# Row 1's expert weights on ScalarE's DMA queue, half of row 1's first layer ahead of row 0's down matmuls, and new orders on VectorE

## The chip, the cores and the metric

The kernel runs on one core of one Trainium2 chip. The metric is the device time of one launch in microseconds. TensorE's clock was granted in full (1.00) throughout the profiled execution.

## What is computed

The reference takes x (8 rows, each 256 positions of 128 features) and one vector of 8 routing scores per row, and computes two layers in sequence:

```python
expert = jnp.argmax(cond_8, axis=-1)                        # layer 0: one expert per row
up   = einsum('bsd,bhd->bsh', x, W_up[expert])   + b_up     # h = 256
gate = einsum('bsd,bhd->bsh', x, W_gate[expert]) + b_gate
x = x + einsum('bsh,bdh->bsd', silu(up) * gate, W_down[expert]) + b_down

# layer 1: the two best experts of 8 by softmax weight, and one shared MLP, i = 512
mlp(x, g, u, d) = (gelu(x @ g) * (x @ u)) @ d
x = x + sum_k mix[b, k] * mlp(x, *skill[sel[b, k]]) + mlp(x, *shared)
```

## The kernel before

**Tiling.** Everything is transposed: the partitions hold features, the free dimension holds the 256 positions of a row. Layer 0 of a row has 2 chunks (C0) of 128 hidden features. Layer 1 of a row has 12 chunks of hidden features (3 MLPs of 4 chunks), taken two at a time: 6 steps. Its matmuls run as three passes in float32r: each operand is split into a rounded part (`_hi`) and the rest (`_lo`), and `product3` issues hi·hi, lo·hi and hi·lo. ScalarE rounds the weights (`round_...`), GpSimd mostly subtracts to give the rest (`rest_...`). The layer 0 of rows 0 and 1 is done in plain float32 straight from the loaded weights (`up0_first`, `gate0_first_rows`, `down0_first`), two instructions for each 128x128 by 128x256 product; rows 2 to 7 go through the split too.

**Queues.** Each engine runs its own list, written out by hand, with semaphores between them. SyncE (`block.sync`) issues nearly all loads on its DMA queue: it reads the expert's number from `top_i` into a register (`value_load`, L269, L278, L286) and issues the load. Its order at the start is w0 of row 0 (`load0(0)`), first third of the shared weights, w0 of row 1 (`load0(1)`, L298), second third, then `load1_first` (half of the gate and up weights of row 0's first expert, the last third of the shared weights, the rest of that expert), x of rows 2 and 3, w0 of row 2, and so on. ScalarE issues only the load of x for rows 0 and 1 (L415). `routed` tells that `top_i` is there.

**TensorE's order at the start** (L877 to L886):

```python
keep_warm(WARM)          # 11 matmuls of zeros
up0_first(0); gate0_first_rows(0)
down0_first(0)           # waits for h0_done, VectorE's products
up0_first(1); gate0_first_rows(1)
up1(0, 0, 0, first=True); up1(1, 0, 1)
layer1(0, first=True)    # per step s: up1(s+2), [down0_first(1) at s=0], down1(s), [up0(2) at s=1]
```

After the matmuls of row 0's down come x1 (`residual0`, L635), its rounding and rest (L640, L644), and `up1`, which needs them. Each step's `h` is made by VectorE (`product`, L655 and L659), rounded by ScalarE (`round_h`, L478), its rest taken by VectorE (`rest_h`, L671), and used by TensorE (`down1`). In the loop VectorE does `product(s+1)` ahead of `rest_h(s)`.

**Tiles for h.** `slot(n)` gives step n (counted over all rows, n = 6b + s) one of three ring tiles, and a fourth tile `h1_hi_apart`/`h1_lo_apart`, placed in another part of SBUF ahead of a pad, for the n in `APART` = (5, 11, 23, 35). These are called kick tiles here.

Of the kernel before, what the change touches and what calls it, by code (L numbers as in the profile page):

```python
# [21 lines left out]
E, TOP_K = 8, 2  # L22
H0, H1 = 256, 512
P = 128
C0, C1 = H0 // P, H1 // P
# [19 lines left out]
STEPS = MLPS * C1 // HALF  # L45
H_RING = 3
W0_RING = 4
GATE_RING = 2
UP_RING = 3
LAG = 2  # L50
APART = (5, 11, 23, 35)
AHEAD = 2
assert STEPS % H_RING == 0 and STEPS % GATE_RING == 0 and STEPS % UP_RING == 0

# [14 lines left out]
def program(nc, x_t, cond, w0_packed, w1_packed, shared_packed, out_t):  # L69
    ctx = ExitStack()  # L70
    with ctx:
# [14 lines left out]
        top_i = sb("top_i", [B, E], U32)  # L86
# [60 lines left out]
        def raw0(b):  # L147
            return w0_raw[b % W0_RING]
# [40 lines left out]
        routed = sem("routed")  # L189
# [49 lines left out]
        def x_piece(n):  # L239

            lo, hi = X_PIECES[n]
            return x_t[lo * S * P:hi * S * P].rearrange("(p s) -> p s", p=P)

        def chunk(t, c):
            return t[:, c * S:(c + 1) * S]

# [3 lines left out]
        @block.sync  # L250
        def _(sp):
            sp.dma_start(route_sb[:, :], cond.rearrange("(b e) -> b e", e=E)).then_inc(route_loaded, 16)
            sp.dma_start(cond_sb[:, :, :].rearrange("p b e -> p (b e)"),
                         cond.partition_broadcast(P)).then_inc(cond_loaded, 16)

            def load_shared(n):
                lo, hi = SHARED_PIECES[n]
                sp.dma_start(w1_raw[0][0][:, lo:hi], shared_packed[:, lo:hi]).then_inc(shared_loaded[n], 16)

            def load_x(n):  # L260
                lo, hi = X_PIECES[n]
                sp.dma_start(x[:, lo * S:hi * S], x_piece(n)).then_inc(x_loaded[n], 16)

            def load0(b):

                sp.wait_ge(routed, 1)
                if b >= W0_RING:
                    sp.wait_ge(x1_done, b - W0_RING + 1)
                expert = sp.value_load(top_i[b:b + 1, 0:1], min_val=0, max_val=E - 1)  # L269
                raw, w = raw0(b), w0_packed[bass.ds(expert, 1), :, :].rearrange("e p n -> (e p) n")  # L270
                sp.dma_start(raw[:, :], w).then_inc(w0_loaded[b % W0_RING], 16)

            def load1(b, k):

                sp.wait_ge(routed, 1)
                if b >= 2:
                    sp.wait_ge(w1_split[k][1], b - 1)
                expert = sp.value_load(top_i[b:b + 1, k - 1:k], min_val=0, max_val=E - 1)  # L278
                sp.dma_start(w1_raw[k][b % 2][:, :],
                             w1_packed[bass.ds(expert, 1), :, :].rearrange("e p n -> (e p) n")  # L280
                             ).then_inc(w1_loaded[k][b % 2], 16)

            def load1_first():

                sp.wait_ge(routed, 1)
                expert = sp.value_load(top_i[0:1, 0:1], min_val=0, max_val=E - 1)  # L286
                w, cut = w1_packed[bass.ds(expert, 1), :, :].rearrange("e p n -> (e p) n"), DOWN1 // 2
                sp.dma_start(w1_raw[1][0][:, 0:cut], w[:, 0:cut]).then_inc(w1_first_loaded, 16)
                load_shared(2)
                sp.dma_start(w1_raw[1][0][:, cut:W1], w[:, cut:W1]).then_inc(w1_loaded[1][0], 16)  # L290

            def store(b):
                sp.wait_ge(y_done, b + 1)
                sp.dma_start(out_t[b, :, :], row(x, b)).then_inc(stored, 16)

            load0(0)
            load_shared(0)
            load0(1)  # L298
            load_shared(1)
            load1_first()  # L300
            load_x(1)
            load0(AHEAD)
            load1(0, 2)
            load_x(2)
            load1(1, 1)
            load0(AHEAD + 1)
            load1(1, 2)
            for b in range(B):
                if b + 2 < B:
                    load1(b + 2, 1)  # L310
                if b:
                    store(b - 1)
                if b + 2 < B:
                    load1(b + 2, 2)
                if b + 2 + AHEAD < B:
                    load0(b + 2 + AHEAD)
            store(B - 1)
            sp.wait_ge(stored, 16 * B)
# [94 lines left out]
        @block.scalar  # L413
        def _(act):
            act.dma_start(x[:, 0:AHEAD * S], x_piece(0)).then_inc(x_loaded[0], 16)  # L415

            def round_x(b):
                for n in (1, 2):
# [129 lines left out]
        def _(dve):  # L548
# [55 lines left out]
            def silu(b):  # L604
                if b != AHEAD:
                    dve.wait_ge(sigmoid0_done, b - (b > AHEAD))
                for c in range(C0):
                    ins = nc.vector.scalar_tensor_tensor(chunk(silu0[b == 1], c), up0_at(b, c), bias0(b, c),
                                                         chunk(sigmoid0, c), ALU.add, ALU.mult)
                ins.then_inc(silu0_done, 1)  # L610

            def product0(b):

                if b:
                    dve.wait_ge(silu0_done, b)
                if b >= AHEAD:
                    dve.wait_ge(gate0_ready, b - AHEAD + 1)
                for c in range(C0):
                    if b < AHEAD:
                        dve.wait_ge(gate0_first, b * C0 + c + 1)  # L620
                    if b == 0:
                        dve.wait_ge(silu0_first, c + 1)
                    nc.vector.scalar_tensor_tensor(chunk(h0_at(b), c), gate0_at(b, c), bias0(b, C0 + c),
                                                   chunk(silu0[b == 1], c),
                                                   ALU.add, ALU.mult).then_inc(h0_done, 1)
# [41 lines left out]
            def rest_h(n, s, parts=1):  # L667
                r = slot(n)
                for i, cols in enumerate(split(parts)):
                    dve.wait_ge(h_hi_done, n + 1 + i)  # L670
                    nc.vector.tensor_tensor(h_lo[r][:, cols], h_at(s, parts)[:, cols], h_hi[r][:, cols].bitcast(F32),  # L671
                                            ALU.subtract).then_inc(h_lo_done, 1)
# [5 lines left out]
            def layer1(b, odd, first=False, residual=True, with0=True, last=False):  # L678

                for s in range(STEPS):  # L680
                    if last and s == STEPS - 2:
                        rest_h(b * STEPS + s, s)
                        product(b * STEPS + s + 1, b, s + 1, HALF)
                    elif last and s == STEPS - 1:
                        rest_h(b * STEPS + s, s, HALF)
                    else:
                        if s < STEPS - 1:
                            product(b * STEPS + s + 1, b, s + 1)
                        else:
                            product((b + 1) * STEPS, b + 1, 0)  # L690
                        rest_h(b * STEPS + s, s)
                    if first and s == 0:
                        rest_x(AHEAD)
                    if s == 0 and not first:
                        residual1(b - 1)
                    if residual:
                        if s == (X_HI_AT if first else RESIDUAL_AT):
                            residual0(b + 1)
                    if first and s == TANH_AT:
                        sigmoid(AHEAD)  # L700
                        silu(AHEAD)
                    if with0:
                        if s == SILU_AT and not first:
                            silu(b + AHEAD)
                        if s == PRODUCT_AT:
                            product0(b + AHEAD)
                        if s == REST_AT:
                            rest_h0(b + AHEAD)
# [7 lines left out]
            rest_x1(0)  # L716
            rest_shared(1)
            silu(1)
            product0(1)
            product(0, 0, 0)  # L720
            layer1(0, 0, first=True)
            for b in range(1, B):
                layer1(b, b % 2, residual=b < B - 1, with0=b + AHEAD < B, last=b == B - 1)
# [4 lines left out]
        def _(pe):  # L728
# [17 lines left out]
                    cols = slice(at + P, at + 2 * P)  # L746
                    product3(chunk(bank, 1), w_hi[:, cols], w_lo[:, cols], m_hi, m_lo, True, True).then_inc(ready, 1)

            def up0_first(b):

                pe.wait_ge(w0_loaded[b], 16)
                for c in range(C0):
                    cols = slice(UP0 + c * P, UP0 + (c + 1) * P)
                    last = nc.tensor.matmul(up0_at(b, c), raw0(b)[:, cols], row(x, b), start=True, stop=True)  # L754
                    if b == 0:
                        last.then_inc(up0_first_ready, 1)
                if b:
                    last.then_inc(up0_ready, 1)

            def gate0_first_rows(b):  # L760
# [116 lines left out]
            pe.wait_ge(x_loaded[0], 16)  # L877
            up0_first(0)
            gate0_first_rows(0)
            down0_first(0)  # L880
            up0_first(1)
            gate0_first_rows(1)
            up1(0, 0, 0, first=True)
            up1(1, 0, 1)
# [48 lines left out]
```

## Time and profile before

| | |
|---|---|
| median of 3 runs | 128.58 us (128.52 to 128.94) |
| the profiled execution: device time, span | 128.72 us, 126.8 us |
| TensorE matmul busy | 122.1 us (96%), 1007 instructions |
| ScalarE, VectorE, GpSimd busy | 100.3, 90.4, 87.2 us |
| HBM | 17.62 MB read, 1.05 MB written |

The device time of the profiled execution has 1.9 us around its span (start and end of the launch). Times inside the profile count from the span's start. A matmul's row has its start and its modelled duration; consecutive matmuls overlap, so the pace is read from the distances of their starts.

### The profile page before, as it was taken

To read this page: it belongs to the slowest core of one execution; us is meant where nothing else is said; L and a number is where in the kernel's file an instruction comes from. 1 tells how busy PE (TensorE), PEld (TensorE's weight loads), DVE (VectorE), ACT (ScalarE), POOL (GpSimd) and SP (SyncE) were. 2 spreads that over 40 slices of the span, in tenths; PEclk is the share of its full clock that TensorE was granted. 3 is DMA by queue.
4 is the path that set the end of the run, shared out by engine and by line. 5 is a ranking of instruction groups with operands and counts; after the bars stand their busy time and mean duration, and the time that the engine had idled before them with its cause. 6 is when DMAs were issued, how large, how long until landed. Compare 5 with 4: busy or idle time off the path is not lost.

```text
span 126.8 us, 2832 instructions
## 1 busy us (share of the span) xinstructions
PE 122.1 (96%) x1007; PEld 119.0 (94%) x1007; DVE 90.4 (71%) x178; ACT 100.3 (79%) x187; POOL 87.2 (69%) x76
## 2 busy tenths in 40 slices
PE   4989999999999999999999999999999999999991
PEld 4758999999999999999999999999999999999991
DVE  3545984998639975698639975699639975758591
ACT  4479899988769976998779976998769965985660
POOL 0014989999887995699586995599666971597000
DMA  2599999386396028700683029400690010001001
GB/s 90 178 267 334 421 416 379 95 289 244 90 348 230 2 46 307 312 3 0 232 298 137 0 37 336 172 0 0 180 346 17 5 45 1 0 0 41 5 0 41
DMA packets 5790, 18.85 MB, mean 149 GB/s; under 512 B 784, under 2 KB 1808, under 8 KB 5776
## 3 DMA queue, kind: packets, MB, share of 16 engines
q1 hardware_dynamic: 5632, 18.41, 41.9%
q10 hardware_dynamic: 144, 0.26, 0.7%
q8 instruction: 8, 0.13, 0.4%
q14 instruction: 6, 0.05, 0.1%
HBM read 17.62 MB, written 1.05 MB: 147 GB/s over the span
## 4 chain that ended last, share of the span: by engine, by line
PE 91%; DMA 4%; DVE 1%; ACT 1%; SPq 1%; issue 1%; ACTq 0%
PE up_ps L732 11%; PE up_ps L735 11%; PE up_ps L731 11%; PE gate_ps L731 10%; PE gate_ps L732 10%; PE gate_ps L735 10%; PE out_ps L731 9%; PE out_ps L735 9%; PE out_ps L732 9%; DMA w_raw<-w 3%; PE up_ps L754 1%; DMA route_sb<-cond 1%; PE out_ps L773 1%; PE up_ps L773 1%; PE gate_ps L763 1%; ACT silu L450 1%
## 5 line engine op out<-in xcount | busy, mean ns | idle before, releaser
L341 POOL TENSOR_TENSOR w_lo<-w_raw,w_hi 128x512 fp32r<-128x512 f32 (+1 forms) x31 | 56.5, 1849 | 10.8 <-ACT w_hi L442 10.6
L655 DVE SCALAR_TENSOR_TENSOR up_ps<-gelu_h,mix,up_ps 128x512 f32<-128x512 f32 x31 | 23.4, 754 | 23.6 <-PE up_ps L735 22.1
L471 ACT ACTIVATE gelu_h<-gate_ps 128x512 f32<-128x512 f32 (+1 forms) x49 | 28.8, 591 | 10.8 <-PE gate_ps L735 10.5
L731 PE MATMUL gate_ps<-x_hi,w_hi 128*128 128x256 f32 x107 | 29.7, 278 | 0.0
L735 PE MATMUL gate_ps<-x_lo,w_hi 128*128 128x256 f32 x107 | 29.6, 277 | 0.0
L732 PE MATMUL gate_ps<-x_hi,w_lo 128*128 128x256 f32 x107 | 29.6, 277 | 0.0
L731 PE MATMUL up_ps<-x_hi,w_hi 128*128 128x256 f32 x107 | 29.6, 277 | 0.0
L732 PE MATMUL up_ps<-x_hi,w_lo 128*128 128x256 f32 x107 | 29.6, 277 | 0.0
L735 PE MATMUL up_ps<-x_lo,w_hi 128*128 128x256 f32 x107 | 29.6, 277 | 0.0
L671 DVE TENSOR_TENSOR h_lo<-up_ps,h_hi 128x512 fp32r<-128x512 f32 x43 | 29.4, 684 | 0.1
L442 ACT CAST w_hi<-w_raw 128x512 fp32r<-128x512 f32 (+1 forms) x31 | 26.0, 844 | 2.1 <-PE out_ps L735 2.1
L478 ACT CAST h_hi<-up_ps 128x512 fp32r<-128x512 f32 x43 | 25.1, 583 | 1.0 <-DVE up_ps L659 0.6
L731 PE MATMUL out_ps<-h_hi,w_hi 128*128 128x256 f32 x88 | 24.6, 280 | 0.0
L735 PE MATMUL out_ps<-h_lo,w_hi 128*128 128x256 f32 x88 | 24.5, 278 | 0.0
L732 PE MATMUL out_ps<-h_hi,w_lo 128*128 128x256 f32 x88 | 24.3, 276 | 0.0
L731 PEld LDWEIGHTS gate_ps<-x_hi,w_hi 128*128 128x128 f32 x107 | 20.1, 188 | 0.0
L735 PEld LDWEIGHTS up_ps<-x_lo,w_hi 128*128 128x128 f32 x107 | 20.1, 188 | 0.0
L735 PEld LDWEIGHTS gate_ps<-x_lo,w_hi 128*128 128x128 f32 x107 | 20.1, 188 | 0.0
L731 PEld LDWEIGHTS up_ps<-x_hi,w_hi 128*128 128x128 f32 x107 | 20.1, 188 | 0.0
L732 PEld LDWEIGHTS gate_ps<-x_hi,w_lo 128*128 128x128 f32 x107 | 20.1, 188 | 0.0
L732 PEld LDWEIGHTS up_ps<-x_hi,w_lo 128*128 128x128 f32 x107 | 20.1, 188 | 0.0
L731 PEld LDWEIGHTS out_ps<-h_hi,w_hi 128*128 128x128 f32 x88 | 16.5, 188 | 0.3 <-DVE h_lo L671 0.2
(102 smaller groups left out, 194.0 us busy)
## 6 DMA issues: line engine op xcount, KB each, us to landing
w_raw<-w SPq DMA_DIRECT2D x15, 768.0 KB, 5.7
w_raw<-w SPq DMA_DIRECT2D x8, 386.5 KB, 5.6
out_t<-x SPq DMA_DIRECT2D x8, 128.0 KB, 4.6
w_raw<-shared SPq DMA_DIRECT2D x3, 256.0 KB, 5.1
w_raw<-w SPq DMA_DIRECT2D x1, 512.0 KB, 5.8
x<-x_t SPq DMA_DIRECT2D x1, 512.0 KB, 7.5
x<-x_t ACTq DMA_DIRECT2D x1, 256.0 KB, 2.6
w_raw<-w SPq DMA_DIRECT2D x1, 256.0 KB, 4.8
```

The source lines that it names most:

```text
L341: nc.gpsimd.tensor_tensor(w1_lo[k][:, lo:hi], w1_raw[k][odd][:, lo:hi], w1_hi[k][:, lo:hi].bitcast(F32), ALU.subtract).then_inc(w1_split[k ...
L442: nc.scalar.copy(w1_hi[k][:, lo:hi], w1_raw[k][odd][:, lo:hi]).then_inc(w1_hi_done, 1)
L450: nc.scalar.activation(chunk(silu0[b], c), up0_at(b, c), ACT.Silu, bias=bias0(b, c)).then_inc(silu0_first, 1)
L471: nc.scalar.activation(gelu_h[s % H_RING][:, cols], gate1_ps[s % GATE_RING][:, cols], ACT.Gelu_apprx_tanh).then_inc(gelu_done, 1)
L478: nc.scalar.copy(h_hi[slot(n)][:, cols], h_at(s, parts)[:, cols]).then_inc(h_hi_done, 1)
L655: ins = nc.vector.scalar_tensor_tensor(h_at(s, parts)[:, cols], gelu_h[r][:, cols], mix[:, bass.ds(b * TOP_K + k - 1, 1)], up, ALU.mult, A ...
L671: nc.vector.tensor_tensor(h_lo[r][:, cols], h_at(s, parts)[:, cols], h_hi[r][:, cols].bitcast(F32), ALU.subtract).then_inc(h_lo_done, 1)
L731: nc.tensor.matmul(out, w_hi, m_hi, start=start, stop=False)
L732: nc.tensor.matmul(out, w_lo, m_hi, start=False, stop=False)
L735: return nc.tensor.matmul(out, w_hi, m_lo, start=False, stop=stop)
L754: last = nc.tensor.matmul(up0_at(b, c), raw0(b)[:, cols], row(x, b), start=True, stop=True)
L773: last = nc.tensor.matmul(out0_at(b), raw0(b)[:, cols], chunk(h0_at(b), c), start=c == 0, stop=c == C0 - 1)
```

## The change

1. SyncE no longer loads w0 of row 1; ScalarE waits for `routed`, reads row 1's expert from `top_i` and issues that load on its own queue, right behind x.
2. SyncE reads row 0's first expert once (`first`) and uses it for w0 and for `load1_first`; so one read of a register and one DMA issue with its read leave its start sequence.
3. TensorE: after row 0's gate matmuls it waits for ScalarE's silu of row 0's first chunk (which reads the PSUM half that is written next), does the first of the two up chunks of row 1, and then row 0's down; the second chunk of row 1 follows.
4. VectorE: `product(0, 0, 0)` goes ahead of `product0(1)`; in steps 0 and 3 of row 0, `rest_h(s)` goes ahead of `product(s+1)`.
5. `APART` goes from (5, 11, 23, 35) to (0, 3, 11, 23, 35): kick tiles for steps n = 0 and 3 and no longer for n = 5.

```diff
-APART = (5, 11, 23, 35)
+APART = (0, 3, 11, 23, 35)
...
+        def w0_of(expert):
+            return w0_packed[bass.ds(expert, 1), :, :].rearrange("e p n -> (e p) n")
...
+            def expert_of(b, k):
                 sp.wait_ge(routed, 1)
+                return sp.value_load(top_i[b:b + 1, k:k + 1], min_val=0, max_val=E - 1)
+            def load0(b, expert=None):
                 if b >= W0_RING:
                     sp.wait_ge(x1_done, b - W0_RING + 1)
-                expert = sp.value_load(top_i[b:b + 1, 0:1], min_val=0, max_val=E - 1)
...
+                sp.dma_start(raw0(b)[:, :], w0_of(expert if b == 0 else expert_of(b, 0))
+                             ).then_inc(w0_loaded[b % W0_RING], 16)
...
-            load0(0)
+            first = expert_of(0, 0)
+            load0(0, first)
             load_shared(0)
-            load0(1)
             load_shared(1)
-            load1_first()
+            load1_first(first)
...
             act.dma_start(x[:, 0:AHEAD * S], x_piece(0)).then_inc(x_loaded[0], 16)
+            act.wait_ge(routed, 1)
+            second = act.value_load(top_i[1:2, 0:1], min_val=0, max_val=E - 1)
+            act.dma_start(raw0(1)[:, :], w0_of(second)).then_inc(w0_loaded[1], 16)
...
                     elif last and s == STEPS - 1:
                         rest_h(b * STEPS + s, s, HALF)
+                    elif first and s in (0, SILU_AT):
+                        rest_h(b * STEPS + s, s)
+                        product(b * STEPS + s + 1, b, s + 1)
...
             silu(1)
+            product(0, 0, 0)
             product0(1)
-            product(0, 0, 0)
...
-            def up0_first(b):
+            def up0_first(b, chunks=range(C0)):
                 pe.wait_ge(w0_loaded[b], 16)
-                for c in range(C0):
+                for c in chunks:
...
-                if b:
+                if b and chunks[-1] == C0 - 1:
                     last.then_inc(up0_ready, 1)
...
             gate0_first_rows(0)
+            pe.wait_ge(silu0_first, 1)
+            up0_first(1, range(1))
             down0_first(0)
-            up0_first(1)
+            up0_first(1, range(1, C0))
             gate0_first_rows(1)
```

## Rows read from the trace of the kernel before

**Rows 1.** The chain that ended last, in order of time: start, us, what.

```profile
0.73 1.35 DMA route_sb<-cond
2.55 0.47 SPq L269
3.50 3.21 DMA w_raw<-w
```

**Rows 2.** Timeline of TensorE's matmuls at the start: start, us, line, tiles, count, [idle before].

```profile
8.22 0.59 PE L763 MATMUL up_ps<-x,w_raw 128*128 128x256 f32 x2
9.04 1.13 PE L773 MATMUL out_ps<-h_first,w_raw 128*128 128x256 f32 x4 [0.22 <-DVE h_first L623]
10.01 1.06 PE L754 MATMUL up_ps<-x,w_raw 128*128 128x256 f32 x4
11.88 0.28 PE L742 MATMUL gate_ps<-x_hi,w_lo 128*128 128x256 f32 x1
```

**Rows 3.** Timeline of TensorE's matmuls from 17 us: two stalls and two kicks.

```profile
16.98 0.28 PE L732 MATMUL out_ps<-h_hi,w_lo 128*128 128x256 f32 x1
...
20.99 0.28 PE L735 MATMUL gate_ps<-x_lo,w_hi 128*128 128x256 f32 x1
...
21.33 0.28 PE L732 MATMUL gate_ps<-x_hi,w_lo 128*128 128x256 f32 x1
...
21.69 0.28 PE L732 MATMUL gate_ps<-x_hi,w_lo 128*128 128x256 f32 x1
...
24.52 0.28 PE L735 MATMUL up_ps<-x_lo,w_hi 128*128 128x256 f32 x1
...
25.04 0.28 PE L732 MATMUL out_ps<-h_hi,w_lo 128*128 128x256 f32 x1
...
29.16 0.28 PE L731 MATMUL out_ps<-h_hi_apart,w_hi 128*128 128x256 f32 x1
...
43.49 0.28 PE L731 MATMUL out_ps<-h_hi_apart,w_hi 128*128 128x256 f32 x1
```

**Rows 4.** Busy time in one stretch: us, PE, PEld, DVE, ACT, POOL, clock, DMA, GB/s.

```profile
6.00:6.50 0.50, 0.50 (x2) 0.00 (x0) 0.43 (x3) 0.50 (x1) 0.00 (x0) 1.00 1.22 381
```

**Rows 5.** DMA issues of the first 6 us: KB each, us from issue to landing.

```profile
x<-x_t ACTq DMA_DIRECT2D x1, 256.0 KB, 2.6
cond_sb<-cond SPq DMA_DIRECT2D x1, 32.0 KB, 2.8
...
w_raw<-w SPq DMA_DIRECT2D x1, 386.5 KB, 4.8
```

**Rows 6.** Timeline of the two queues' issues in the same stretch.

```profile
0.72 0.38 ACTq L415 DMA_DIRECT2D x<-x_t  x1
1.20 0.37 SPq L253 DMA_DIRECT2D cond_sb<-cond  x1
...
5.08 0.34 SPq L271 DMA_DIRECT2D w_raw<-w  x1
```

**Rows 7.** Timeline of GpSimd: its only two waits from 12 to 28 us.

```profile
12.16 0.62 POOL L368 TENSOR_SCALAR sigmoid<-tanh 128x512 f32<-128x512 f32 x1 [1.67 <-DVE w_lo L575]
...
18.65 2.40 POOL L341 TENSOR_TENSOR w_lo<-w_raw,w_hi 128x1024 fp32r<-128x1024 f32 x1 [0.43 <-ACT w_hi L442]
```

**Rows 8.** Timeline of ScalarE in row 0.

```profile
15.25 0.59 ACT L478 CAST h_hi<-up_ps 128x512 fp32r<-128x512 f32 x1 [0.56 <-DVE up_ps L659]
...
17.51 1.59 ACT L442 CAST w_hi<-w_raw 128x1024 fp32r<-128x1024 f32 x2
```

**Rows 9.** Timeline of VectorE in row 0.

```profile
13.73 0.88 DVE L623 SCALAR_TENSOR_TENSOR h_first<-gate_ps,w_raw,silu 128x256 f32<-128x256 f32 x2
14.53 1.28 DVE L659 TENSOR_TENSOR up_ps<-gelu_h,up_ps 128x512 f32<-128x512 f32 x2
...
23.42 0.75 DVE L655 SCALAR_TENSOR_TENSOR up_ps<-gelu_h,mix,up_ps 128x512 f32<-128x512 f32 x1
24.07 0.69 DVE L671 TENSOR_TENSOR h_lo<-up_ps,h_hi 128x512 fp32r<-128x512 f32 x1
```

More of the change, by code:

```diff
@@ L262, in load_x @@
                 sp.dma_start(x[:, lo * S:hi * S], x_piece(n)).then_inc(x_loaded[n], 16)
-            def load0(b):
+            def expert_of(b, k):
                 sp.wait_ge(routed, 1)
+                return sp.value_load(top_i[b:b + 1, k:k + 1], min_val=0, max_val=E - 1)
+            def load0(b, expert=None):
                 if b >= W0_RING:
                     sp.wait_ge(x1_done, b - W0_RING + 1)
-                expert = sp.value_load(top_i[b:b + 1, 0:1], min_val=0, max_val=E - 1)
-                raw, w = raw0(b), w0_packed[bass.ds(expert, 1), :, :].rearrange("e p n -> (e p) n")
-                sp.dma_start(raw[:, :], w).then_inc(w0_loaded[b % W0_RING], 16)
+                sp.dma_start(raw0(b)[:, :], w0_of(expert if b == 0 else expert_of(b, 0))
+                             ).then_inc(w0_loaded[b % W0_RING], 16)
             def load1(b, k):
-                sp.wait_ge(routed, 1)
                 if b >= 2:
                     sp.wait_ge(w1_split[k][1], b - 1)
-                expert = sp.value_load(top_i[b:b + 1, k - 1:k], min_val=0, max_val=E - 1)
+                expert = expert_of(b, k - 1)
                 sp.dma_start(w1_raw[k][b % 2][:, :],
@@ L281, in load1, with load1_first @@
                              ).then_inc(w1_loaded[k][b % 2], 16)
-            def load1_first():
-                sp.wait_ge(routed, 1)
-                expert = sp.value_load(top_i[0:1, 0:1], min_val=0, max_val=E - 1)
+            def load1_first(expert):
                 w, cut = w1_packed[bass.ds(expert, 1), :, :].rearrange("e p n -> (e p) n"), DOWN1 // 2
```

## The prediction

> **What bounds the kernel now.** I read the page's engine table, then the chain of waits, then TensorE's timeline. TensorE is busy 96% of the span, and the chain has three parts. First comes routing and the first weights: the scores land at 2.08, the expert's number is read from 2.55, the load of w0 of row 0 is issued at 3.50 and lands 3.21 us later, at 6.71 [rows 1]. Then come row 0's first matmuls with small stalls, and from 11.88 on matmuls back to back to 124 us with two more stalls. So three things can move the time: when w0 of row 0 lands, the stalls of TensorE, and the pace of its matmuls. All else is cover.
>
> The stalls: a plain float32 instruction takes 0.216 us (0.43 for the two from 8.22) [rows 2]. Row 0's gate ends its issue at 8.65 and row 0's down starts at 9.04, so 0.39 us are empty, and the four down instructions take 0.97 instead of 0.86 because the second chunk's product is just late. With the late start of the very first (0.08) and 0.03 at 10.01, the stretch from 6.85 holds 4.92 us for 20 instructions that need 4.32: 0.60 us empty. From 20.99 to 21.33 two steps take 0.34 where 0.235 is the pace: 0.10 lost. From 24.52 to 25.04 two steps take 0.52 where 0.227 is: 0.29 lost [rows 3].
>
> The pace: from 16.98 to 20.99 there are 34 steps, 117.8 ns each; from 21.69 to 24.52 there are 25, 113.2 ns each. The short stall at 21.1 left the fast pace, the one at 24.8 the slow one. It stays slow for 34 steps until the kick tile at 29.16, and from there to the next kick at 43.49 it is 126 steps in 14.33 us, 113.7 with the kick's own slow steps (some 8 at 120 ns) in it [rows 3]. So a kick ends in the fast pace whether the pace before it was slow or fast, in each of the four places (the later three look like 43.49), and a stall may end in either.
>
> **The change, part by part.**
>
> 1. *w0 of row 1 from ScalarE.* It is now issued at 5.08 and takes 4.8 us, so it lands at 9.88, and TensorE's 10.01 start waits for it [rows 2, 5, 6]. ScalarE is idle then; its read and issue should take what SyncE's do, 0.95 us from 2.55 to 3.50 [rows 1]. The Exp table and the softmax may come 0.2 us later; the 1.5 us before VectorE's first product cover that. The load no longer has 256 KB of shared weights ahead of it, which at 381 GB/s [rows 4] are 0.67 us. So it lands between 7.7 (right behind w0 of row 0, 386.5 KB at that rate, 1.0 us after 6.71) and 9.2 (9.88 less 0.67, with all the delays it had). I take 8.7, nearer to its own row than to the ideal, since the other transfers of this stretch also trail their rate. SyncE saves a read and an issue, 1.1 us, and one more read later. I cost that at nothing: the DMA engines are working through what was issued before (share 1.22), so earlier issues queue; if it did help, ScalarE's casts would come earlier.
>
> 2. *Does w0 of row 0 land later?* This is the price that no row gives. Both transfers share the same 16 DMA engines. Lower bound 0; upper bound 1.0 us if they share evenly (386.5 KB more at 381 GB/s). The nearest rows: x is issued by ScalarE at 0.72 and lands at 3.3, and 32 KB of scores are issued by SyncE at 1.20 and land only at 4.0, after 2.8 us [rows 5, 6], where the 0.2 KB of scores needed 1.35 [rows 1]. The later transfer waited for the earlier, and did not share with it. I take 0, since SyncE's issue should be as early as ScalarE's, and keep 1.0 for the range. The Trainium skill ("DMA: Bandwidth & Descriptors", Queues, rings and completion order) says that each DMA engine goes round the queues and switches only after a whole packet; with packets of a few rows each this would be even sharing, and the sum below would lose up to 1.0 us. By that rule the scores should have come in between x; the trace speaks against it as far as one pair of transfers can.
>
> 3. *Half of row 1's up ahead of row 0's down.* Its two instructions, 0.43 us, fit the 0.39 hole. Landing at 8.7, they run from 8.8 to 9.23; the down follows without its inner wait, 9.23 to 10.10 (before: to 10.01); then 6 instead of 8 instructions, 1.30, and layer 1 starts at 11.40 instead of 11.77: 0.37 earlier. With a landing by 8.6 it is 0.52, with 9.2 it is 0.10 later. Silu's wait costs nothing (done by 8.1). x1, its rounding and rest then come 0.1 later, and still before TensorE asks.
>
> 4. *Product ahead of row 1's product.* ScalarE waited 0.56 us for the product that ran from 14.53, behind `product0(1)` at 13.73 [rows 8, 9]. Now the product starts at 13.7, the wait goes, and the casts behind it, up to the one at 17.51, come some 0.5 earlier. GpSimd waited 0.43 for that cast at 18.65; else it has no gap since 12.16, and its operation of 2.40 us ends at 21.06, just when TensorE's stall ends [rows 3, 7]. So GpSimd releases TensorE 0.43 less 0.1 earlier, at 20.75; TensorE arrives at 20.63 to 20.75. The stall of 0.10 is nearly gone and the 0.37 survive: 0.40 by then. What is late next is GpSimd itself; if it started later, all would wait for it. In step 0 the rest ahead of the product delays `product(1)` by some 0.6 us, to a rounding that now has more room; I cost it at nothing. `product0(1)` ends 0.5 later, by 15.2, and is asked for at 15.6.
>
> 5. *Rest ahead of product in step 3.* The stall at 24.52 ends with the rest of h at 24.07 plus 0.69, which stood behind a product from 23.42 [rows 3, 9]. Swapped, it starts 0.65 earlier: the stall of 0.29 goes. The product moves behind by 0.6; ScalarE wants it at 24.65, and it is done 24.8 on the old scale: hardly late, and the use of it is a step away.
>
> 6. *Kick tiles.* The kick at n = 3 comes 4.3 us ahead of n = 5's: 34 steps at 4.6 ns less, 0.15. n = 0's kick saves up to 0.15 before 21, but there GpSimd sets the time; and if the rest of a stall leaves the slow pace until n = 3, 25 steps now fast cost 0.11. I take 0.10 as the net of all.
>
> **Sum.** 0.40 + 0.29 + 0.10 = 0.79 us less; since three covers are thin (GpSimd's list, the product of step 3, w0's landing), I take a fifth off: 0.6. The profiled execution took 128.72 (span 126.8 and 1.9 around), 0.14 above the median of 128.58. So 128.1 on its scale and 128.0 on the median's. Nothing after row 0 changes: TensorE has no stall there to win.
>
> **The rivals.**
>
> *A. Landing at its worst, still in order.* w0 of row 1 at 9.2 holds the down behind it: TensorE 0.10 later, x1 0.6 later, GpSimd's release 0.43 earlier and 0.6 later. About 0.15 lost at 21, then 0.29 and 0.10 won: 128.35. For it: its own landing of 9.88; against: those delays need not repeat.
>
> *B. Even sharing.* Each of the 16 DMA engines takes turns between the two queues within the transfers, and w0 of row 0 lands 0.5 to 1.0 later; all of part 1 to 3 shifts with it, while w0 of row 1 is there in time. At 0.75: 0.52 - 0.75 = 0.23 lost, 0.39 won, 128.4; at 1.0 it is 128.6. For it: both loads go through the same engines and are issued together; against: the scores' landing. The round-robin rule of the Trainium skill's page above would be this case.
>
> *C. Slower: ScalarE issues first.* If its read is done a tenth of a microsecond ahead, w0 of row 1 is served first everywhere, and w0 of row 0 lands like the second in line, 1.0 to 2.5 later (7.7 to 9.2). The whole start chain hangs on it, TensorE and GpSimd alike. The gains are 0.52 + 0.39 = 0.91 here, so it decides from a delay of 0.9; at the likely 1.5 it gives 129.2. For it: both read the same tile on the same semaphore; against: no row shows ScalarE to be quicker.
>
> *D. The change does not do what it says.* The kick at n = 0 or 3 leaves the slow pace, or GpSimd holds TensorE at 21 as before: 0.3 to 0.4 less, 128.2.
>
> **Chances.** Forecast 0.50, A 0.10, B 0.15, C 0.15, D 0.10. A measurement of this kernel can tell 0.3%, 0.39 us, from no change. The forecast's own range is 127.65 to 128.25. Faster by more: nine tenths of the forecast's cases, some of D and B, 0.54; slower: most of C and a little of B, 0.15; the rest, 0.31, within. The range goes from 127.6 (landing by 8.6, all parts in full: 0.52 + 0.10 + 0.29 + 0.15 less, with a little off) to 128.95, which leaves out the longer half of C and little else.
>
> **What the profile would show.** Right: w0 of row 0 landing at 6.7 and of row 1 before 8.8; the down of row 0 starting at 9.1 to 9.3; the first layer 1 matmul 0.4 earlier; no wait of ScalarE before L478; no gap before n = 3's down, and 113 ns steps from there. Wrong: a first matmul at 7.3 or later (B, C), a gap between 8.65 and the down (A), a gap at 20.7 of more than 0.2 (GpSimd), or 118 ns steps after 25.5.

## The result and the profile after

The changed kernel takes 130.45 us, median of 4 runs (129.48 to 131.38); the kernel before, beside it, 128.61 (128.52 to 128.94). The ratio is 1.0135 [1.0077, 1.0193]: 1.35% slower, where 128.0 was forecast and the range ended at 128.95. The four times stand in two pairs: 129.48 and 129.62 with TensorE's granted clock at 1.00, 131.29 and 131.38 with a mean of 0.987 and 0.986. The profiled execution is one of the upper pair (131.29 us, span 129.4). Here and below, a run more than 1.5% above the fastest of its kernel is left out of the ratio, though not of the median; that is so for two of e2's six runs (131.98 and 132.84).

The page of the changed kernel: the span, TensorE's clock and what the DMA engines moved, in 40 slices of 3.2 us.

```profile
span 129.4 us, 2832 instructions
...
PEclk9986999999999999999999999999999999999999
...
GB/s 88 117 403 408 415 417 192 5 228 273 118 185 323 144 0 189 358 107 0 60 369 225 0 5 267 251 11 0 92 358 84 3 43 3 0 0 41 0 5 41
```

The span grew by 2.6 us, and all the difference is made in the first 14 of them: the clock dips in the third and fourth slice only. Then two transfers of the chain of waits at the start, to be read beside the first and the last line of [rows 1]:

```profile
0.73 1.54 DMA route_sb<-cond
3.69 4.60 DMA w_raw<-w
```

The load of w0 of row 0 takes 4.60 us instead of 3.21. (The scores' own landing is 0.19 later here; e5's profile has 1.58, the others 1.33 to 1.35, so this is of the execution and not of the change.) Who was beside it? The timeline of all engines at the issue, and the DMA issues from 3 to 6 us with the KB of each and the time to landing:

```profile
3.64 0.38 ACTq L421 DMA_DIRECT2D w_raw<-w  x1
3.69 0.34 SPq L276 DMA_DIRECT2D w_raw<-w  x1
```

```profile
w_raw<-w ACTq DMA_DIRECT2D x1, 386.5 KB, 4.5
w_raw<-w SPq DMA_DIRECT2D x1, 386.5 KB, 4.6
```

ScalarE issues row 1's load 0.05 us ahead of SyncE's, and the two land nearly together, at 8.12 and 8.29. From 6 to 7 us the DMA queues' rows are these (q1 is SyncE's, q10 ScalarE's; packets, MB, share of 16 engines):

```profile
q1 hardware_dynamic: 67, 0.21, 51.1%
q10 hardware_dynamic: 66, 0.20, 50.3%
```

67 packets of the one and 66 of the other: each load gets half. The rows of 3,092 bytes that the records hold go on in this way from 6.0 us until ScalarE's load runs out (31 and 32 in the first half microsecond, 36 and 34 in the second).

Before 6.0 the split is not even: from 4.0 to 6.0 us it is 42 rows of ScalarE's load and 18 of SyncE's (58 and 29 in e2 below), so the load that was issued first by 0.05 us also starts first. That the engines take turns between the loads, and are not split between them, shows in the landings. The trace keeps the sixteen increments that a load gives to its semaphore as it lands: those of ScalarE's load come at 7.57 to 8.12, those of SyncE's at 7.76 to 8.29, and none of either comes early. In the kernel before, w0 of row 0 alone has them at 5.99 to 6.71.

Windows of the changed kernel (stretch, length, busy share and count of PE, PEld, DVE, ACT, POOL, then PEclk, DMA share, GB/s):

```profile
4.50:5.00 0.50, 0.50 (x3) 0.40 (x2) 0.47 (x6) 0.50 (x1) 0.00 (x0) 1.00 1.07 93
5.00:5.50 0.50, 0.50 (x3) 0.36 (x3) 0.03 (x1) 0.49 (x2) 0.00 (x0) 1.00 0.61 124
5.50:6.00 0.50, 0.50 (x3) 0.14 (x1) 0.34 (x2) 0.48 (x2) 0.00 (x0) 1.00 0.63 155
...
8.00:9.00 1.00, 0.57 (x2) 0.52 (x3) 0.00 (x0) 0.00 (x0) 0.00 (x0) 0.81 1.04 397
9.00:10.00 1.00, 1.00 (x4) 0.82 (x3) 0.00 (x0) 0.46 (x1) 0.00 (x0) 0.50 1.06 399
...
11.00:12.00 1.00, 1.00 (x4) 0.82 (x3) 0.48 (x1) 0.98 (x2) 0.61 (x1) 0.50 1.03 395
12.00:13.00 1.00, 1.00 (x6) 0.87 (x6) 0.48 (x1) 0.99 (x3) 0.84 (x2) 0.98 1.06 411
```

Two things are to be seen in the windows. The first 1.5 us of the pair of loads move 93, 124 and 155 GB/s; the kernel before has, in the same stretches,

```profile
4.50:5.00 0.50, 0.50 (x3) 0.41 (x2) 0.42 (x4) 0.01 (x1) 0.00 (x0) 1.00 0.77 155
5.00:5.50 0.50, 0.50 (x2) 0.41 (x2) 0.22 (x1) 0.48 (x2) 0.00 (x0) 1.00 0.81 291
5.50:6.00 0.50, 0.50 (x2) 0.36 (x2) 0.40 (x4) 0.50 (x1) 0.00 (x0) 1.00 1.02 358
```

155, 291 and 358. And from 9 to 12 us TensorE is busy throughout at a granted clock of 0.50, that is 1.2 instead of 2.4 GHz (the clock is at 1.00 until 8.6 and at 0.50 from there to 12.0). TensorE's timeline (start, us, line, tiles, count, [idle before]), which answers to [rows 2]:

```profile
8.43 1.01 PE L763 MATMUL up_ps<-x,w_raw 128*128 128x256 f32 x2 [2.36 <-DMA w_raw<-w]
9.23 1.06 PE L763 MATMUL gate_ps<-x,w_raw 128*128 128x256 f32 x2
...
11.79 0.72 PE L763 MATMUL up_ps<-x,w_raw 128*128 128x256 f32 x2
12.35 1.03 PE L782 MATMUL out_ps<-h_first,w_raw 128*128 128x256 f32 x4
...
14.32 0.47 PE L750 MATMUL gate_ps<-x_hi,w_hi 128*128 128x256 f32 x1
```

The warm-up matmuls end at 6.07, and 2.36 us of nothing follow. Not all of that is the load's: in the profile of the kernel before the same eleven matmuls end at 6.57, in e1's at 5.81 and in e2's at 6.68. Then two plain float32 instructions take 0.86 us (9.23 to 10.09) where they took 0.43 [rows 2]. From the first matmul to the first of layer 1 it is 5.89 us (8.43 to 14.32) against 4.73 before (6.85 to 11.58), although the hole ahead of the down is filled, as meant (11.79, 12.35).

The whole path can be read from when TensorE starts the same matmul in each kernel. The numbers are microseconds later (+) or earlier (-) than before; the columns are the first matmul, the first of layer 1, four on the way, and the last. The heads give the start before. (The prediction's 11.77 for layer 1 is where the last plain instruction ends by the pace; the first row of layer 1 stands at 11.58.)

| kernel | 6.85 | 11.58 | 19.46 | 25.39 | 32.38 | 35.78 | 123.90 |
|---|---|---|---|---|---|---|---|
| after | +1.58 | +2.74 | +2.74 | +2.39 | +2.22 | +2.56 | +2.56 |
| e1 orders, kicks | -0.08 | -0.09 | -0.13 | -0.60 | -0.77 | -0.64 | -0.65 |
| e2 load alone | +1.52 | +1.49 | +1.49 | +1.53 | +1.38 | +1.38 | +1.37 |
| e3 more warm-up | +1.32 | +0.85 | +0.88 | +0.60 | +0.43 | +0.65 | +0.65 |
| e4 SyncE issues it | -0.11 | +0.60 | +0.91 | +0.55 | +0.39 | +0.74 | +0.74 |
| e5 kicks alone | +0.31 | +0.28 | +0.19 | +0.34 | +0.17 | +0.21 | +0.21 |
| e6 orders alone | -0.10 | -0.13 | -0.34 | -0.61 | -0.76 | -0.42 | -0.42 |
| e7 issued later | +0.03 | +4.11 | +3.92 | +3.44 | +3.27 | +3.43 | +3.43 |
| e8 old loads | +0.06 | +0.91 | +0.91 | +0.56 | +0.39 | +0.71 | +0.72 |
| e9 warm, no half | +1.59 | +1.47 | +1.28 | +0.80 | +0.63 | +0.88 | +1.19 |
| e10 w0 in two | -0.52 | -0.42 | +0.44 | +0.34 | +0.31 | +0.44 | +0.76 |

So the loss of after is 1.58 before the first matmul and 1.16 in row 0 and 1's layer 0; the orders give 0.35 back by 25.39. Another 0.17 comes back by 32.38, but e2 and e6, which keep the old kick tiles, gain 0.15 in that stretch too, so it is not shown to be the kicks'. From 32.38 to 35.78 0.34 is lost again. (e5 starts 0.31 late because the scores landed late in its profiled execution.)

### The profile page after: what moved, and what is told of

Read it like the earlier page. It is cut to its first block, busy times and chain, and to the rows that moved or that the text cites. A ratio compares the mean times of both kernels' runs of the same rounds, so it can differ in the third digit from the quotient of the medians.

```text
span 129.4 us, 2832 instructions
## 1 busy us (share of the span) xinstructions
PE 122.8 (95%) x1007; PEld 119.8 (93%) x1007; DVE 90.4 (70%) x178; ACT 100.5 (78%) x187; POOL 87.1 (67%) x76
## 4 chain that ended last, share of the span: by engine, by line
PE 73%; POOL 16%; DMA 5%; DVE 2%; issue 1%; SPq 1%
POOL w_lo L344 9%; PE up_ps L740 9%; PE up_ps L744 8%; PE up_ps L741 8%; PE gate_ps L744 8%; PE gate_ps L740 8%; PE gate_ps L741 8%; PE out_ps L744 7%; PE out_ps L740 7%; PE out_ps L741 7%; DMA w_raw<-w 4%; POOL w_lo L332 2%; POOL w_lo L350 2%; DMA route_sb<-cond 1%; PE up_ps L763 1%
## 5 line engine op out<-in xcount | busy, mean ns | idle before, releaser
L677 DVE TENSOR_TENSOR h_lo<-up_ps,h_hi 128x512 fp32r<-128x512 f32 x42 | 28.7, 684 | 0.1
L484 ACT CAST h_hi<-up_ps 128x512 fp32r<-128x512 f32 x42 | 24.5, 582 | 0.5 <-DVE up_ps L661 0.4
L744 PE MATMUL out_ps<-h_lo,w_hi 128*128 128x256 f32 x86 | 23.9, 278 | 0.0
L741 PE MATMUL out_ps<-h_hi,w_lo 128*128 128x256 f32 x86 | 23.7, 276 | 0.0
L740 PE MATMUL out_ps<-h_hi,w_hi 128*128 128x256 f32 x86 | 23.7, 276 | 0.0
L744 PEld LDWEIGHTS out_ps<-h_lo,w_hi 128*128 128x128 f32 x86 | 16.1, 188 | 0.1
## 6 DMA issues: line engine op xcount, KB each, us to landing
w_raw<-w SPq DMA_DIRECT2D x7, 386.5 KB, 6.2
out_t<-x SPq DMA_DIRECT2D x8, 128.0 KB, 4.5
w_raw<-w ACTq DMA_DIRECT2D x1, 386.5 KB, 4.5
```

Source lines behind the costliest of these rows:

```text
L484: nc.scalar.copy(h_hi[slot(n)][:, cols], h_at(s, parts)[:, cols]).then_inc(h_hi_done, 1)
L740: nc.tensor.matmul(out, w_hi, m_hi, start=start, stop=False)
L741: nc.tensor.matmul(out, w_lo, m_hi, start=False, stop=False)
L744: return nc.tensor.matmul(out, w_hi, m_lo, start=False, stop=stop)
```

## The experiments

**The theories.** First: the two queues share the DMA engines evenly, so the urgent load is delayed by the other one, and the gap that it leaves lets TensorE's clock fall; the rest of the change brings what was forecast. Rivals: ScalarE's load is not the cause, but what else the change does at the start (the half of row 1's up that holds row 0's down, the table load of ScalarE that now comes later), or the new orders and kick tiles cost time themselves.

**e1: orders and kick tiles, old loads, no half ahead.** The kernel before with parts 4 and 5 of the change:

```diff
-APART = (5, 11, 23, 35)
+APART = (0, 3, 11, 23, 35)
...
+                    elif first and s in (0, SILU_AT):
+                        rest_h(b * STEPS + s, s)
+                        product(b * STEPS + s + 1, b, s + 1)
...
+            product(0, 0, 0)
             product0(1)
-            product(0, 0, 0)
```

> Parts 4 and 5 alone on the kernel before (orders of VectorE, kick tiles; both loads of w0 stay on SyncE, no half of row 1's up ahead). Theory 1 (the loss of the whole change is the load on the second queue, and the forecast of parts 4 and 5 holds): 0.10 (the stall at 21.1) + 0.29 (the stall at 24.5) + 0.10 to 0.15 (kick) = 0.4 to 0.5 us less than before, about 128.1. Theory 2 (the orders or the kicks cost something too): 128.6 or more, with a new stall of TensorE in the first 30 us.

Measured: 128.20 us (128.08 to 128.38, 6 runs), before 128.80; ratio 0.9958 [0.9942, 0.9974]. This version is faster than both kernels, by 0.4% against the one before. The stall that was at 24.52 [rows 3] is gone; TensorE's timeline of e1 goes from the last up matmul into the kick without a gap:

```profile
24.20 0.28 PE L738 MATMUL up_ps<-x_lo,w_hi 128*128 128x256 f32 x1
24.32 0.28 PE L734 MATMUL out_ps<-h_hi_apart,w_hi 128*128 128x256 f32 x1
```

**e2: the load alone.** The changed kernel without the half ahead, the orders and the kick tiles; only w0 of row 1 on ScalarE's queue and the one register read less remain.

```diff
-APART = (0, 3, 11, 23, 35)
+APART = (5, 11, 23, 35)
...
-            pe.wait_ge(silu0_first, 1)
-            up0_first(1, range(1))
             down0_first(0)
-            up0_first(1, range(1, C0))
+            up0_first(1)
```

> Parts 1 and 2 alone: row 1's w0 from ScalarE, SyncE's shorter list; TensorE's order, VectorE's orders and kick tiles as before. Theory 1 (the two loads share the DMA engines row by row and land together, some 1.4 us later than row 0's alone): w0 of row 0 lands at 8.1 instead of 6.7, device time 129.7 to 130.2 where TensorE's clock stays at 1.00, and some 1.8 us more in those executions where it is granted half speed during the idle time. Theory 2 (the loss comes from the half of row 1's up ahead of row 0's down): 128.6 here.

Measured: 130.69 us (129.82 to 132.84, 6 runs), ratio 1.0123 [1.0081, 1.0166]. The load alone costs nearly all that the change costs. The chain of waits of e2, whose profiled execution took 130.10 with the clock at 1.00:

```profile
3.50 4.74 DMA w_raw<-w
...
8.37 0.68 PE up_ps L760 x2
```

3.50 is the old issue time [rows 1], so SyncE is not late; the transfer is, by 1.53 us. That is the whole +1.52 of the table, and it stays to the end (+1.37). TensorE was idle for 1.69 us here and kept its clock (in two of the other five executions the mean was 0.987; the longest, 132.84, had 0.998 and is not explained). The half ahead is thereby cleared as the main cause. The windows of e2:

```profile
4.50:5.00 0.50, 0.50 (x3) 0.40 (x2) 0.44 (x5) 0.50 (x1) 0.00 (x0) 1.00 1.09 148
5.00:5.50 0.50, 0.50 (x2) 0.40 (x2) 0.07 (x1) 0.47 (x3) 0.00 (x0) 1.00 0.77 136
5.50:6.00 0.50, 0.50 (x2) 0.36 (x2) 0.43 (x3) 0.50 (x1) 0.00 (x0) 1.00 0.84 216
```

The start of the pair is as slow as in after, with the same issue time as before: 7, 155 and 142 GB/s less than before over half a microsecond each, 0.15 MB.

**e3: the changed kernel with 19 warm-up matmuls instead of 11.**

```diff
-WARM = 11
+WARM = 19
```

> The changed kernel with 19 instead of 11 warm-up matmuls, so that TensorE is busy until row 0's w0 lands. Theory 1 (the spread of the change's runs, 129.5 and 131.3, is the clock falling to half in the 2.5 us in which TensorE waits for w0): all runs near 129.5, granted clock 1.00 in all. Theory 2 (the two levels come from something else, such as the landing times): both levels remain.

Measured: 129.38 us (129.19 to 129.97, 6 runs), ratio 1.0059 [1.0036, 1.0082], granted clock 1.00 in all six. The upper level went with TensorE's gap; the lower one (129.5) stays. TensorE's timeline of e3:

```profile
5.68 2.00 PE L883 MATMUL out_ps<-zeros_m,zeros_w 128*128 128x512 f32 x8
8.17 0.67 PE L763 MATMUL up_ps<-x,w_raw 128*128 128x256 f32 x2 [0.49 <-DMA w_raw<-w]
```

So the half clock costs the changed kernel 1.8 us in the executions that have it (131.3 against 129.5).

**e4: both loads on SyncE's queue, back to back.** The changed kernel, with w0 of row 1 issued by SyncE right behind w0 of row 0 and nothing added on ScalarE:

```diff
             load0(0, first)
+            load0(1)
             load_shared(0)
...
-            act.wait_ge(routed, 1)
-            second = act.value_load(top_i[1:2, 0:1], min_val=0, max_val=E - 1)
-            act.dma_start(raw0(1)[:, :], w0_of(second)).then_inc(w0_loaded[1], 16)
```

> The changed kernel with row 1's w0 issued by SyncE right behind row 0's, ahead of the shared weights, and nothing from ScalarE but x. Theory 1 (only the sharing between two queues hurts; one queue serves in order): w0 of row 0 lands at 6.7 again, row 1's at 7.7 to 9.2, clock 1.00, and the forecast made for the change comes true here: 127.6 to 128.3. Theory 2 (any earlier load of row 1's w0 delays row 0's): row 0's lands after 7.5 and the time is above 128.6.

Measured: 129.44 us (128.88 to 129.68, 12 runs), ratio 1.0043 [1.0027, 1.0059], clock 1.00. One queue keeps the order: w0 of row 0 lands at 6.60 and row 1's at 8.32. The second of the two is thus in at nearly the same time as the second in the changed kernel (8.29), but the first is not held up. Layer 0 runs as forecast (first matmul at 6.74, down at 8.97). But the first third of the shared weights now stands third in line. The chain of waits of e4:

```profile
5.00 4.99 DMA w_raw<-shared
10.01 0.62 ACT w_hi L530
```

It lands at 9.99; in the kernel before it was issued at 3.88 and took 3.5 us, so it landed at about 7.4. ScalarE's cast and GpSimd's rest of it follow, and TensorE waits for them. The timeline of e4:

```profile
10.71 1.32 POOL L339 TENSOR_TENSOR w_lo<-w_raw,w_hi 128x512 fp32r<-128x512 f32 x1 [10.28 <-ACT w_hi L530]
12.18 0.35 PE L748 MATMUL gate_ps<-x_hi,w_hi 128*128 128x256 f32 x1 [0.82 <-POOL w_lo L339]
```

At 15.49 TensorE waits for GpSimd once more (0.34 us idle), which takes the loss from 0.60 to 0.91 in the table. It is the order of bytes that is paid for: 386.5 KB more ahead of what is needed next, be it w0 of row 0 (after) or the shared weights (e4). The expected gain did not come, for a wait that I had not seen.

**e5: kick tiles alone,** `APART = (0, 3, 11, 23, 35)` in the kernel before. **e6: orders alone,** the diff of e1 without its first two lines.

> The kernel before with only the kick tiles moved from n = 5 to n = 0 and 3. Theory 1 (the pace gain is real and apart from the orders): steps of 113 ns from 25.6 instead of from 30, 0.15 us less, and a bit more before 21 that the wait for GpSimd swallows: 128.4 to 128.7 beside before's 128.6 to 128.8, too little for the times but plain in the steps. Theory 2 (the gain of parts 4 and 5 together comes mostly from the kicks): 0.3 to 0.5 us less.

> The kernel before with only VectorE's orders. Theory 1 (both stalls of TensorE in row 0 go): 0.3 to 0.4 us less than before, no stall at 21.1 and none at 24.5; since it is a stall at 21.1 that leaves the fast pace, the slow one may then last to n = 5's kick, which costs 0.1 of it. Theory 2: 0.1 us less or nothing.

Measured: e5 128.97 (128.56 to 129.27, 12 runs), before 128.97, ratio 0.9992 [0.9977, 1.0007]; e6 128.42 (128.12 to 128.72, 10 runs), ratio 0.9957 [0.9941, 0.9974]. All that e1 gains, 0.55 us, is the orders; the kick tiles change nothing that can be measured. The 0.55 is more than the 0.3 to 0.4 expected of e6, and its profile keeps a small stall (0.21 us lost at 20.6) where none was expected.

**e7: ScalarE's load later.** The changed kernel, with one more wait ahead of ScalarE's read, for the landing of the 32 KB of scores. It moves ScalarE's issue from 3.64 to 5.01.

```diff
+            act.wait_ge(cond_loaded, 16)
             act.wait_ge(routed, 1)
```

> The changed kernel with ScalarE's issue of row 1's w0 held back until the softmax's scores have landed (some 4.0 us), so that it comes about 1.1 us after row 0's. Theory 1 (what hurts is that the two loads are served row by row at the same time): w0 of row 0 lands at 6.7 to 7.1, row 1's at 8.0 to 8.8, no half clock, and the time falls from 129.5 or 131.3 to 128.0 to 128.9; the shared weights, which now share with row 1's w0, decide where in it. Theory 2 (the second queue as such slows row 0's load, or its own is slow): row 0's w0 lands after 7.5 and the time is above 129.2.

Measured: 131.65 us (130.79 to 132.55, 6 runs), ratio 1.0193 [1.0144, 1.0243]. The half of it that tests the theory came out: w0 of row 0 lands at 6.75 and the first matmul is at 6.88, where they were before. The other half missed, and the time with it: w0 of row 1 was expected at 8.0 to 8.8 and landed at 11.38. It now shares with all that SyncE has queued. Only 3 of its 128 rows move before 7.5. From 7.5 to 9 us the DMA queues' rows are these:

```profile
q10 hardware_dynamic: 75, 0.23, 39.6%
q1 hardware_dynamic: 113, 0.21, 38.4%
```

That is an equal share of the engines' time, but the two queues together move 288 GB/s here, where SyncE's alone moved 398 from 6.0 to 6.5. From 9.5 to 11.4 ScalarE's queue has 12% and SyncE's 89%. TensorE's timeline of e7, then its DMA issue:

```profile
11.52 0.99 PE L764 MATMUL up_ps<-x,w_raw 128*128 128x256 f32 x2 [2.67 <-DMA w_raw<-w]
12.30 1.91 PE L783 MATMUL out_ps<-h_first,w_raw 128*128 128x256 f32 x4
```

```profile
w_raw<-w ACTq DMA_DIRECT2D x1, 386.5 KB, 6.4
```

Part 3 of the change shows its price here: row 0's down, which before started at 9.04 [rows 2], stands behind a matmul that waits for row 1's weights. 2.67 us of idle again end in half the clock, in three of six executions (132.3 us on average, against 130.9 for the other three):

```profile
12.00:13.00 1.00, 1.00 (x4) 0.82 (x3) 0.00 (x0) 0.00 (x0) 0.00 (x0) 0.50 1.04 413
```

**e8: the half ahead with the old loads.** As e4, but `load0(1)` behind `load_shared(0)`, where it was before.

> The changed kernel with all loads of w0 in their old order on SyncE (row 1's w0 behind the first shared weights): parts 3, 4 and 5. Theory 1 (half of row 1's up ahead of row 0's down is only as good as the landing of row 1's w0): w0 of row 1 lands at 9.8, the down starts at 10.3 instead of 9.04 and layer 1 0.6 to 0.8 us later: 0.5 to 0.9 us above parts 4 and 5 alone (128.2), so 128.7 to 129.1. Theory 2 (the order of TensorE is neutral, because GpSimd sets the time): within 0.2 us of 128.2.

Measured: 129.16 us (128.87 to 129.86, 12 runs), ratio 1.0022 [1.0003, 1.0041]. Against e1 the ratio is 0.0064 higher, 0.8 us. The chain of waits of e8:

```profile
5.10 4.78 DMA w_raw<-w
...
10.01 0.67 PE up_ps L761 x2
```

and its timeline:

```profile
10.52 1.03 PE L780 MATMUL out_ps<-h_first,w_raw 128*128 128x256 f32 x4
```

w0 of row 1 lands at 9.87, as before, and the down of row 0 waits for it, 1.48 us later than its 9.04 of before [rows 2]. Part of this comes back, as half of row 1's up is then done: layer 1 starts 0.91 later. So without an early w0 of row 1 the half ahead costs; whether it pays with one is tested in e9.

**e9: e3 without the half ahead,** 19 warm-up matmuls, the TensorE lines as in the diff of e2.

> The changed kernel with 19 warm-up matmuls (as before, 129.38) and TensorE's old order, so row 0's down ahead of all of row 1's up. Theory 1 (with row 1's w0 there in time, the half ahead fills the hole before row 0's down and layer 1 starts 0.4 to 0.5 us earlier for it): 129.6 to 129.9 without it. Theory 2 (GpSimd's list sets the time of the next 10 us, so TensorE's earlier start is lost in stalls): 129.3 to 129.5.

Measured: 129.67 us (129.31 to 130.07, 8 runs), ratio 1.0056 [1.0031, 1.0081], against 1.0059 [1.0036, 1.0082] of e3. The ratios do not tell them apart. In the profiles the first matmul is at +1.32 in e3 and +1.59 in e9, where the 19 warm-up matmuls took 6.98 instead of 6.07 us and ended last. Counted from there, layer 1 starts 0.47 earlier in e3 and 0.12 in e9, so the half ahead is worth 0.35 at that point; at 32.38 it is 0.89 and 0.96, and nothing is left of it. What took it is not settled, nor why e9's profile loses another 0.31 behind 35.78.

**e10: w0 of row 0 in two loads.** e1, with the up and gate part of w0 of row 0 as a load of its own and the down part behind it:

```diff
-                sp.dma_start(raw[:, :], w).then_inc(w0_loaded[b % W0_RING], 16)
+                if b:
+                    sp.dma_start(raw[:, :], w).then_inc(w0_loaded[b % W0_RING], 16)
+                else:
+                    sp.dma_start(raw[:, 0:DOWN0], w[:, 0:DOWN0]).then_inc(w0_loaded[0], 16)
+                    sp.dma_start(raw[:, DOWN0:W0], w[:, DOWN0:W0]).then_inc(down0_loaded, 16)
...
             def down0_first(b):
+                if b == 0:
+                    pe.wait_ge(down0_loaded, 16)
```

> Parts 4 and 5 on the kernel before (128.2), and row 0's w0 in two loads on SyncE: up, gate and biases (258.5 KB) first, the down weights (128 KB) behind. Theory 1 (the time is set by when the first matmul's weights land, and a shorter first load lands earlier, a third of 1.0 us): first matmul at 6.4 to 6.6 instead of 6.85, 0.2 to 0.4 us less, 127.8 to 128.0. Theory 2 (the landing is set by the slow first rows of each DMA engine, not by the bytes; and what follows is set by the shared weights and by GpSimd): within 0.1 us of 128.2.

Measured: 129.22 us (128.44 to 129.79, 12 runs), ratio 1.0029 [1.0008, 1.0050]. The first part lands at 6.19 and TensorE starts at 6.33, 0.52 earlier than before; 0.42 of it reach layer 1. By 19.46 it is lost, and the time is 0.4 us over before's where 0.2 to 0.4 less was expected. In the profiled execution the cause is a collision that no theory had. The timeline of VectorE, GpSimd and TensorE in e10:

```profile
16.44 1.29 POOL L334 TENSOR_TENSOR w_lo<-w_raw,w_hi 128x512 fp32r<-128x512 f32 x1
16.56 1.45 DVE L669 TENSOR_TENSOR x_lo<-x,x_hi 128x256 fp32r<-128x256 f32 x1
...
19.33 0.39 PE L739 MATMUL out_ps<-h_hi,w_hi 128*128 128x256 f32 x1 [0.76 <-DVE h_lo L676]
```

VectorE's small subtraction, 0.41 us in the kernel before, takes 1.45, having begun 0.12 us behind GpSimd's; what VectorE does next is late by 1 us, and TensorE has a hole before 19.33. In e1 VectorE begins first (16.31, GpSimd at 16.78), and the subtraction takes 0.43.

## Why the prediction was wrong

**The step that failed** is part 2, "does w0 of row 0 land later?", with "I take 0, since SyncE's issue should be as early as ScalarE's". SyncE's issue was as early (0.05 us behind; in e2 at its old 3.50), and it did not help: the load took 4.60 us, 4.74 in e2, against 3.21. Two terms make the 1.4 to 1.5 us, by an estimate from the windows. The other load's 386.5 KB at 400 GB/s of the windows are 1.0 us; that was the upper bound that I gave, and it was no bound. The slow start is most of the rest: the 0.15 MB that e2 moved less are 0.4 us at that rate. Why two loads start more slowly than one is not explained by any run here; e7 has the same where the second load comes in (288 GB/s for 398). e4 and e7 close the case for the second queue: with nothing on it in that stretch, w0 of row 0 takes 3.1 to 3.3 us, all else of the change being there.

**What misled.** I argued from x and the scores that a later transfer waits for an earlier one on the other queue [rows 5, 6]. The DMA view of the kernel before, in two halves of that stretch, says something else. From 2.00 to 2.65 us:

```profile
q10 hardware_dynamic: 96, 0.19, 95.4%
```

and from 2.65 to 3.30:

```profile
q1 hardware_dynamic: 103, 0.02, 15.8%
q10 hardware_dynamic: 16, 0.01, 5.0%
```

x was nearly through when the first row of the scores started, 1.4 us after their issue, and 1.35 is what the small load needs by itself [rows 1]. They met only in x's last 16 rows, so the pair could not tell sharing from waiting. The rule that I weighed against it, of the Trainium skill ("DMA: Bandwidth & Descriptors", Queues, rings and completion order), is that each DMA engine goes round the queues and drains a whole packet, typically 9 to 17 descriptors, before it switches. The going round is what the changed kernel shows: 67 and 66 rows. The length of a turn differs: a load has 128 rows, 8 for each of 16 engines by an estimate, so with a row to a descriptor a whole packet of 9 or more would have finished one of the loads on each engine first, and no increment of either came before 7.57. The measurement decides; the turns here are shorter. The Trainium skill ("DMA: Bandwidth & Descriptors", Issuing engines are not separate DMA queues) also says that a second issuing engine saves only the time of issuing; the trace agrees, as the changed kernel moves about 400 GB/s behind 6 us with two queues or one.

**Rival B**, whose sign was a first matmul at 7.3 or later (it came at 8.43), was the mechanism ("even sharing", chance 0.15), with its delay mis-sized (0.5 to 1.0 for 1.4) and its price too: at 1.4 its own formula gives 0.52 - 1.4 + 0.39, 0.49 slower, 129.1; 129.4 to 129.6 was measured at full clock. Its 0.3 to 0.5 more is the place that comes after: from 32.38 to 35.78 the changed kernel loses 0.34. The chain of waits of after there:

```profile
34.47 1.30 POOL w_lo L344
35.78 1.26 POOL w_lo L332
...
37.08 0.38 PE up_ps L740
```

GpSimd's list, with no gap from 30.85, sets TensorE's time at 37.08. The chain of e6 has the same (an operation of L329 that ends at 34.07, TensorE at 34.11). All kernels with the new orders lose 0.13 to 0.35 in that stretch of the table, and e2 and e5, without them, lose nothing and 0.04: GpSimd takes part of what they gained. That it is GpSimd in each of them was not tried by an experiment. The prediction said "Nothing after row 0 changes"; this is the second step that failed.

**Rival C** (ScalarE's load first) had the nearest time, 129.2, for another reason: ScalarE did issue first, by 0.05 us, and had 42 of the first 60 rows, but from 6.0 on the two were served in turn, and both ended together.

**The clock** was in no case of the prediction. Before, TensorE's gap ahead of the first matmul was short (0.28 us, clock 1.00 throughout); a late load was priced as its delay alone. (In e1 and e8 it was 0.95 and 1.11 us, the clock at 1.00 as well.) With 2.36 us of gap the granted clock fell to 0.50 from 8.6 to 12.0: 1.16 + 0.47 (what the half ahead gives in e3) = 1.6 us in the profile, 1.8 between the pairs of times.

**Part 1**, w0 of row 1 taken at 8.7: it landed at 8.12, as the sharing brings it forward. **Part 3**: that the two instructions "fit the 0.39 hole" held (11.79 to 12.35, no gap), and layer 1 is 0.47 us earlier in e3, counted from the first matmul, against 0.52 forecast for an early landing; the time of the whole kernel shows none of it (e9); and it made row 0 depend on row 1's load, which cost 0.9 in e8 and, with a first matmul on time, 4.1 in e7 (half clock included). **Part 4** (0.40 with part 3 by 21 us) and **part 5** (0.29): both stalls are gone in e1, and the orders alone measured 0.55 us (e6). In the table e1 gains 0.47 from 19.46 to 25.39, where 0.39 was forecast, and e6 0.27. (e6's gain ahead of 19.46 is not the orders': its steps take 113 ns where before's take 118 from 12.0 on, ahead of any changed order, and so do e5's.) These two parts were right in place and near in size. **Part 6**, 0.10 for the kick tiles: not measurable alone, e5's interval reaches from -0.30 to +0.09 us. The pace that it was to give came without it: from 25.39 to 32.38, where the kick at n = 3 was to save 0.15, e5 gains 0.17, but e2 and e6 with the old tiles gain 0.15. What sets the pace stays open.

The parts together: the load alone is +1.58 us by e2's ratio, and some +1.2 in its three runs at full clock (129.82, 130.05 and 130.10 over 128.80); the orders are -0.55, kicks and half ahead about 0. That is +0.65 at full clock, where 129.48 and 129.62 are +0.9 over 128.61. The missing 0.25 is of the size of what is lost at 35 us; that it is the same is not shown. What keeps the kernel of the change from its aim is that w0 of row 1 can come early only ahead of something: on ScalarE's queue ahead of half of w0 of row 0, on SyncE's ahead of the shared weights. Of the kernels here e1 is the fastest.

## What to carry to other kernels

A second queue adds no bandwidth; what is issued on it shares the engines with the first. A load that the path waits for gets later by the whole time of what is issued beside it, here 1.0 us for the bytes and 0.4 more for a slow start. A load that is issued late on a second queue shares with all that is queued on the first, and can itself come very late (6.4 us in e7). Price a late first load as its delay plus what the clock may do after the gap. Judge how two transfers were served from the rows of both queues in one window, not from issue and landing. A matmul moved ahead into a hole makes all behind it wait for its data: ask what it costs when that data is a microsecond late.

## What the runs showed of the hardware

- **Two queues, two transfers of one size.** 67 and 66 packets in one microsecond, after 42 and 18 in the two before; both landed at 8.1 to 8.3, 4.5 and 4.6 us after issue, where one alone took 3.2. The start was slow: 148, 136 and 216 GB/s in three half microseconds (e2), against 155, 291 and 358 for one load issued at the same time.
- **TensorE's clock after a gap.** 2.36 and 2.67 us of nothing were followed by a granted clock of 0.50, but in only some executions of the same program (2 of 4 of after, 3 of 6 of e7); the profiled executions of e2, e8 and e1 had 1.69, 1.11 and 0.95 us and stayed at 1.00, as before with 0.28.
- **VectorE beside GpSimd.** `x_lo = x - x_hi`, two operands in SBUF, took 0.41 to 0.43 us undisturbed, and 1.45 (e10) or 1.37 (e4, at 10.94 beside GpSimd's 10.71) when a subtraction of GpSimd had just begun. It ended 0.28 to 0.29 us after GpSimd's operation in both, and so it did in after (19.39, 0.64 us) and e3 (17.50, 0.62 us). In e6 VectorE began first, at 16.54, and GpSimd's subtraction of 16.60 took 1.52 instead of 1.29. The Trainium skill ("SBUF — State Buffer", SBUF: two separate sides) says that the pair of ports which the two engines share is locked by whichever instruction starts first, for its whole length; the trace agrees. A change in when a transfer lands can so shift one instruction by 0.1 us and cost 1 us behind it.
